# Where the state-space weights are halved and turned: from TensorE in their own stage to transfers beside the attention

**Profile.** How to read it: one execution, slowest core, us unless ns; L and a number is a source line. 1 busy time by engine, 2 the same in 40 slices (tenths; PEclk the granted TensorE clock), 3 DMA queues, 4 the chain that set the end, 5 groups by cost and what they waited for, 6 DMA issues and landing times. The chain is left out here.

```text
span 2808.0 us, 51611 instructions
## 1 busy us (share of the span) xinstructions
PE 2508.4 (89%) x15612; PEld 1321.9 (47%) x15612; DVE 1759.2 (63%) x2401; ACT 1416.4 (50%) x2068; POOL 988.3 (35%) x888
## 2 busy tenths in 40 slices
PE   6799999999999682799998999999999999999967
PEld 3344444444444231455555555554554555554543
DVE  4355555555555343687687686786785885876854
ACT  3355555555555302575465464574573763764631
POOL 1000000000000010186384483582781871862851
PEclk8899999999999895899999999999999999999988
DMA  3433433343334203233132132131231330331301
GB/s 107 141 90 90 98 94 90 89 98 93 91 89 98 87 15 23 88 130 109 34 120 93 62 118 67 64 126 57 94 116 38 115 123 13 120 123 34 113 19 45
DMA packets 205071, 239.63 MB, mean 85 GB/s; under 512 B 64512, under 2 KB 132608, under 8 KB 196800
## 3 DMA queue, kind: packets, MB, share of 16 engines
q1 hardware_dynamic: 204992, 238.77, 29.6%
HBM read 174.73 MB, written 12.85 MB: 67 GB/s over the span
## 5 line engine op out<-in xcount | busy, mean ns | idle before, releaser
L806 ACT ACTIVATE probs<-bank 128x512 f32<-128x512 f32 x512 | 304.8, 597 | 410.7 <-PE bank L731 406.0
L1143 PE MATMUL bank<-xT_hi,w_in_h 128*128 128x512 f16 x1152 | 437.7, 380 | 47.5 <-DVE conv L1447 47.5
L1447 DVE SCALAR_TENSOR_TENSOR conv<-bank,chan,conv 128x510 f32<-128x510 f32 (+2 forms) x480 | 351.9, 745 | 169.3 <-ACT conv L1309 140.7
L1143 PE MATMUL bank<-xT_lo,w_in_h 128*128 128x512 f16 x1152 | 437.1, 379 | 0.0
L1143 PE MATMUL bank<-xT_hi,w_in_l 128*128 128x512 f16 x1152 | 437.0, 379 | 0.0
L850 DVE TENSOR_REDUCE neg_max<-bank 128x2 f32<-128x512 f32 x512 | 324.2, 685 | 94.7 <-PE bank L712 94.3
L1619 POOL TENSOR_TENSOR g_t<-acum_slot,cb_diag 128x512 f32<-128x512 f32 x256 | 320.7, 1274 | 73.6 <-ACT acum_slot L1335 70.1
L677 POOL COPY vals_slot<-vals 128x80 f32 (+1 forms) x64 | 16.3, 256 | 848.8 <-PE bank L742 848.8
L1630 POOL TENSOR_TENSOR gated<-y,gate 128x512 f32 (+1 forms) x128 | 198.0, 1547 | 71.6 <-DVE y L1492 71.6
L842 DVE SCALAR_TENSOR_TENSOR q_l<-bank,q_h 128x512 f16<-128x512 f32 x128 | 87.9, 687 | 200.7 <-ACT q_h L785 200.7
L1290 PE MATMUL bank<-wout_h,gated_h 128*128 128x512 f16 x512 | 194.7, 380 | 21.2 <-DVE gated_l L1592 21.2
(11 more groups left out here) (213 smaller groups left out, 4432.6 us busy)
## 6 DMA issues: line engine op xcount, KB each, us to landing
acum_slot<-acum_rows SPq DMA_DIRECT2D x64, 1024.0 KB, 4.8
in_raw<-_L_attn_b_in_proj_w_dram SPq DMA_DIRECT2D x128, 256.0 KB, 4.5
rope_raw<-in_L_attn_a_Wq_rope_dram SPq DMA_DIRECT2D x64, 256.0 KB, 2.8
q_b<-q_h SPq DMA_DIRECT2D x128, 128.0 KB, 2.3
q_a<-q_h SPq DMA_DIRECT2D x128, 128.0 KB, 2.3
q_a<-q_l SPq DMA_DIRECT2D x128, 128.0 KB, 2.4
out_raw<-L_attn_b_out_proj_w_dram SPq DMA_DIRECT2D x64, 256.0 KB, 4.8
grow_slot<-grow_rows SPq DMA_DIRECT2D x128, 128.0 KB, 5.0
```

Of the source, the lines that this page charges most:

```text
L806: nc.scalar.activation(probs[u][:, :, :].rearrange("p e q -> p (e q)"), st_bank[u % 2][:, :], ACT.Exp, scale=EXP_SCALE).then_inc(exp_done, 1)
L1143: last = nc.tensor.matmul(b_proj[h][:, :], x, w, start=i == 0, stop=i == len(passes) - 1)
L1447: nc.vector.scalar_tensor_tensor(acc[:, :, back:], src[:, :, 0:256 - back], chan[:, ds(t0, 1), 3 - back], acc[:, :, back:], ALU.mult, ALU. ...
```

**Starting point.**

- time, median of 3 runs: 2810.81 us (2808.83 to 2813.72)
- the profiled execution's own time: 2809.74 us
- its span in the profile: 2808.0 us
- TensorE matmul busy: 2508.4 us (89%)
- VectorE busy: 1759.2 us (63%)
- ScalarE busy: 1416.4 us (50%)
- GpSimd busy: 988.3 us (35%)
- DMA moved: 239.63 MB, mean 85 GB/s

**Reference program.**

```python
x = x + attn_a(layernorm(x))     # 128 heads, content 4 wide, rotary part 64 wide, values 4 wide
x = x + ffn(layernorm(x))
x = x + attn_b(layernorm(x))     # state space
x = x + ffn(layernorm(x))

def attn_b(x):                   # INTER 8192, 128 heads of 64, 8 groups, chunks of 128
    proj = einsum('bsd,ed->bse', x, in_proj_w)          # gate 8192 | h, B, C 10240 | dt 128
    gate, hBC, dt = split(proj)
    hBC = silu(causal_conv4(hBC) + conv_b)
    ...                          # Y_diag (decay within a chunk), Y_off (state of the chunk before)
    y = Y + hs * D
    g = y * silu(gate)
    gg = g * rsqrt(mean over each of the 8 groups (g * g) + EPS)
    return einsum('bsi,oi->bso', gg * norm_w, out_proj_w)
```

**Change tried.** Beside the attention, for each of its 64 pairs, GpSimd now issues transfers that load 128 rows each of the gate and the convolved weights of one state-space pair and a 128 x 512 piece of the out-projection. GpSimd multiplies the latter by the norm's weight, ScalarE and VectorE cut both into halves, and GpSimd's transfers store the halves to DRAM. Every fourth pair the B and C weights go the same way. In the state space SyncE loads these halves with transposing DMAs, so TensorE no longer turns weights, and no engine cuts them. The projections get four banks (two for the convolved part, two for the gate). The broadcast sums have one buffer, and the differences go into decay buffers of their own, two of them, in which the weighing by C·B is also done in place. The square moves from GpSimd to ScalarE. In the attention, the scores for the maxima are spread over seven of the eight parts of a step in place of four, the turn of the maxima comes at the fourth part in place of the second, the row of maxima is moved by one DMA in place of two, and the outputs are stored by one DMA of all 128 partitions in place of four of 5.

```diff
@@ attention, SyncE
-                    for e in range(2):
-                        sp.dma_start(q_b[k % 4][MAX_ROW:MAX_ROW + 1, e, :],
-                                     neg_row[k % 2][8 * e:8 * e + 8, :]
-                                     ).then_inc(row_landed[k % 2], 16)
+                    sp.dma_start(q_b[k % 4][MAX_ROW:MAX_ROW + 1, :, :], neg_row[k % 2][:, :]
+                                 ).then_inc(row_landed[k % 2], 16)
...
+                    sp.dma_start(out_rows[ds(pr, 1)].rearrange("a p q -> (a p) q"), ot[k % 2][:, :]
+                                 ).then_inc(out_landed[k % 2], 16)
@@ attention, GpSimd
+                def load_weights(pr, k):
+                    alone(pool, m.held)
+                    pool.dma_start(pair_raw[k % 2][:, :, :], w_pairs[ds(pr, 1)].rearrange("t p z n -> (t p) z n")
+                                   ).then_inc(w_landed[k % 2], 16)
+                    pool.dma_start(out_raw[k % 2][:, :], w_out[k % 4][:, ds((pr - k % 4) * P, D)]
+                                   ).then_inc(w_landed[k % 2], 16)
...
+                def store_weights(pr, k):
+                    alone(pool, m.held)
+                    pool.dma_start(m.pair_cut[ds(pr, 1)].rearrange("t a s p n -> (t p) (a s) n"),
+                                   pair_p[k % 2][:, :, :, :].rearrange("p a s n -> p (a s) n")
+                                   ).then_inc(cut_stored[k % 2], 16)
+                    pool.dma_start(out_to[k % 4][:, :, ds((pr - k % 4) * P, D)], out_p[k % 2][:, :, :]
+                                   ).then_inc(cut_stored[k % 2], 16)
...
                 def step(pr, k):
+                    weigh_out(pr, k)
+                    if has(pr - 1):
+                        pool.wait_ge(cut_lo, pr * 2)
+                        store_weights(pr - 1, k + 3)
...
                     if has(pr + 1):
+                        pool.wait_ge(out_weighted, pr + 1)
+                        load_weights(pr + 1, k + 1)
                         value_slot(pr + 1, k + 1)
@@ attention, TensorE
+                        if u < 3 and has(pr + 1):
+                            for n in range(4 + u, 5 + u + u // 2):
+                                scores_for_max(pr + 1, k + 1, n)
+                        if u == 3 and has(pr + 1):
+                            turn_max(pr + 1, k + 1)
                         if u >= 4 and has(pr + 2):
-                            scores_for_max(pr + 2, k + 2, 2 * u - 8)
-                            scores_for_max(pr + 2, k + 2, 2 * u - 7)
-                        if u == 1 and has(pr + 1):
-                            turn_max(pr + 1, k + 1)
+                            scores_for_max(pr + 2, k + 2, u - 4)
@@ attention, ScalarE (VectorE cuts the low halves alike)
+                        if u == 3:
+                            high_pair(pr, k)
+                        if u == 4 and has(pr + 1):
+                            take_max(pr + 1, k + 1)
...
+                        if u == 6:
+                            high_out(pr, k)
@@ state space
+    def turned_pair(sp, n, k):
+        src = m.pair_cut[ds(n, 1)].rearrange("t a s p n -> (t a s p) n")
+        sp.dma_start(w_pair[k][:, :, :], src, transpose=True).then_inc(in_landed[k], 16)
...
-    b_proj, b_w, b_t, b_l, b_y, b_x, b_o = (m.bank[0:2], *m.bank[2:8])
+    b_proj, (b_t, b_l, b_y, b_x) = (m.bank[0:2], m.bank[2:4]), m.bank[4:8]
@@ state space, SyncE
+            def load_rows_and_out(g, j, k):
+                n = g * GP + j
+                sp.wait_ge(diff_done, n * 4 + CREDIT)
+                alone(sp, m.held)
+                sp.dma_start(acum[:, :, :], acum_rows[ds(n, 1)].rearrange("a e t -> (a e t)").partition_broadcast(P)
+                             ).then_inc(acum_landed, 16)
+                sp.wait_ge(off_scaled, n - 1 + CREDIT)
...
+                load_out(g, j, k)
@@ state space, TensorE, one step
                 turn_hs(g, j, k, 0, first)
                 turn_hs(g, j, k, 1, first)
                 if not first:
                     outputs(n - 1, 1 - k, 1)
...
+                    pe.wait_ge(in_landed[1 - k], (g * GP + j + k) * 8 + 16)
...
                 if ahead:
-                    multiply(0, tile, 0)
-                    multiply(0, tile, 1)
-                if beyond:
...
-                    turn(src, 0, tile + 2)
-                turn_out(g, j, k)
+                    multiply(w, order[0], 0, turn, 0)
+                    multiply(w, order[0], 0, turn, 1)
```

More of the change, by code:

```diff
@@ L23 @@
 GROUPS = 8
+B_TILE = 2 * PAIRS
 GP = PAIRS // GROUPS
@@ L573, in walk @@
         def walk(eng, step):
-            step(0, 0)
-            with eng.Fori(0, 14) as i:
+            for pr in range(5):
+                step(pr, pr % 4)
+            with eng.Fori(0, 13) as i:
                 for k in range(1, 5):
-                    step(i * 4 + k, k % 4)
+                    step(i * 4 + 4 + k, k % 4)
             for pr in range(57, PAIRS):
@@ L683, in step @@
                         value_slot(pr + 1, k + 1)
+                load_weights(0, 0)
+                load_bc(0)
                 value_slot(0, 0)
                 walk(pool, step)
+                pool.wait_ge(cut_lo, 2 * PAIRS)
+                store_weights(PAIRS - 1, PAIRS - 1)
+                for k in range(2):
+                    pool.wait_ge(cut_stored[k], 16 * PAIRS)
+                pool.wait_ge(bc_stored, 16 * 2 * GROUPS)
             @block.tensor
@@ L766, in _ @@
                 for n in range(2):
-                    for u in range(8):
+                    for u in range(8 - 4 * n):
                         scores_for_max(n, n, u)
@@ L854, in step @@
                 def step(pr, k):
-                    if has(pr + 4):
-                        cut_rope(pr + 4, k + 4)
+                    for n in range(4, 8):
+                        if has(pr + 1):
+                            maximum(pr + 1, k + 1, n)
+                        if n == 5 and has(pr + 4):
+                            cut_rope(pr + 4, k + 4)
                     if has(pr + 3):
                         queries(pr + 3, k + 3, 0)
-                    for n in range(8):
+                    low_pair(pr, k)
+                    for n in range(4):
                         if has(pr + 2):
                             maximum(pr + 2, k + 2, n)
-                        if n == 5 and has(pr + 3):
+                        if n == 2 and has(pr + 3):
                             queries(pr + 3, k + 3, 1)
+                    low_out(pr, k)
                 dve.wait_ge(neg_cleared, 2)
@@ L889, in _ @@
             def _(sp):
-                sp.dma_start(total[:, :], out_rows[:, 4, :]).then_inc(total_landed, 16)
+                rows = out_rows.rearrange("r (e b v) (h q) -> (r e) b v h q", e=2, b=2, h=2)
+                for b in range(2):
+                    sp.dma_start(total[:, :].rearrange("p (h b q) -> p h b q", h=2, b=2)[:, :, b, :],
+                                 rows[:, b, 4]).then_inc(total_landed, 16)
                 for g in range(DC):
-                    sp.dma_start(mixed[:, g, :], out_rows[32 * g:32 * g + 32, 0:4, :]).then_inc(mix_landed, 16)
-                sp.wait_ge(mix_landed, 16 * DC)
+                    for b in range(2):
+                        sp.dma_start(mixed[:, g, :].rearrange("p (h b q) -> p h b q", h=2, b=2)[:, :, b, :],
+                                     rows[32 * g:32 * g + 32, b, 0:4]).then_inc(mix_landed, 16)
+                sp.wait_ge(mix_landed, 32 * DC)
             @block.gpsimd
@@ L990, in state_space @@
     steps_k = [sb(f"steps_slot{k}", [P, 40]) for k in range(2)]
-    acum_k = [sb(f"acum_slot{k}", [P, 2, TOK]) for k in range(2)]
+    acum = sb("acum_bcast", [P, 2, TOK])
+    decay = [sb(f"decay{k}", [P, 2, TOK]) for k in range(2)]
     grow_k = [sb(f"grow_slot{k}", [P, HALF]) for k in range(2)]
@@ L1016, in state_space @@
     clip_done = sem("clip_done")
-    acum_landed = [sem(f"acum_landed{k}") for k in range(2)]
+    acum_landed = sem("acum_landed")
     grow_landed = [sem(f"grow_landed{k}") for k in range(2)]
@@ L1242, in step @@
                 if ahead:
-                    multiply(1, tile + 1, 0)
+                    multiply(w, order[1], 1, turn, 0)
                 if first:
@@ L1269, in tail @@
                 if more:
-                    multiply(1, tile + 1, 1)
+                    multiply(w_pair[0], 0, 1, turn, 1)
                 pe.wait_ge(rstd_done, g + 1)
@@ L1278, in tail @@
                 if more:
-                    turn(raw[1], 1, tile + 3)
-                    cb_products(g + 1, 1)
-                    cb_products(g + 1, 2)
+                    pe.wait_ge(off_taken, g + 2 + CREDIT)
                 pe.wait_ge(skip_added, g * 16 + 16 + CREDIT)
+                for k in range(2):
+                    pe.wait_ge(wout_landed[k], g * 64 + 64)
                 for t in range(TT):
@@ L1335, in decays, with square @@
                     nc.scalar.activation(a, a, ACT.Exp, scale=-1.0).then_inc(decay_done, 2)
```

(70 more changed lines are left out.)

405 lines of the change are left out of this document (204 added, 201 removed).

**Effect.** The edit cost 4.0% of the run time.

| | before | after |
|---|---|---|
| time, median | 2810.3 us (2808.83 to 2813.72, 4 runs) | 2922.09 us (2917.71 to 2926.5, 4 runs) |
| ratio, 95% interval | | 1.0396 (1.0376 to 1.0416) |
| span of the profiled execution | 2808.0 us | 2918.0 us |
| attention: first query projection to last product with the values | 85.1 to 961.9, 876.8 us | 85.5 to 1029.5, 944.0 us |
| from there to the first state-space projection | 178.6 us | 165.3 us |

The change is slower by 4%. The attention is 67 us longer and the state space 56 us; 13 us come back between them, where the first weights now need no turn and no cut (whether that is the reason was not tested).

The account below looks back on a forecast made before the run. The prediction took TensorE to bound the kernel where the change acts: 2811 - 100 (weight turns) - 30 (four banks) + 40 (attention transfers) = about 2720 us, range 2640 to 2830, with chances of 0.76 faster, 0.04 same, 0.20 slower.

Parts of the forecast that it names:

- 130 us in the state space: State space: about 100 us from weight turns taken off TensorE, and some 30 us from four banks.
- All on the bounding engine: State space: in-projection and out-projection weight turns leave TensorE, 15.6 us per 250 us, about 100 us over 1610 us.
- I count nothing: State space: cuts leaving VectorE and ScalarE and the square leaving GpSimd shorten chains, but those engines have slack; no gain counted.
- 0.6 us a pair: Attention: added transfers make moves land later and the maximum's row is issued later; about 40 us cost.
- 80 to 90% forecast: Attention: DMA share rises from 39.2% to near 80 to 90% with about 2 MB more a pair.
- strongest way to a slower kernel: Attention: late row of maxima holds next scores 2.5 us in 64 pairs, 160 us not 40, near 2840 us; slower 0.20.
- turning loads: State space: a load longer than a step (about 25 us) would also slow the kernel, but has a whole step to land.
- The cuts on VectorE and ScalarE: Attention: about 120 us more on VectorE's 441, much the same on ScalarE's 425; both still fit beside TensorE.
- Four banks: State space: projections wait about 50 us for a bank VectorE's taps still read; four banks give back some 30 us.

**Why the prediction was wrong.**

The forecast was 2720 us, 3% faster; the kernel takes 2922.09 us against 2810.3, 4% slower. The main cause is twofold. The transfers of the weights beside the attention cost about 100 us: with most of them cut to an eighth, and the cuts on the engines kept, the changed kernel takes 2820.9 us (one run). The squares moved to ScalarE cost about 54 us: put back on GpSimd, they bring the changed kernel to 2868.6 us. And the gain that was to pay for this, 130 us in the state space, is not there: with the squares back on GpSimd the state space takes 1620.5 us, against 1622.7 in the kernel before.

**"All on the bounding engine": the step that failed.** The prediction took TensorE, busy 92% of the state space, for its bound, and counted the whole of the weights' turns, 100 us, as gain. The size was not the error: in seven of the eight groups the turns are 106.2 us by the records. (The records overlap: a block of four is shown as 0.60 us, and the next matmul starts 0.43 us after it began. An estimate of the time that the 177 blocks held the engine is 76 us.) With 9 of the 12 turns (transposes of weights) of a step left out of the kernel before, and nothing else changed, the time is 2812.06 us against 2809.05; the 58 us taken from TensorE came back as 49 us more of waiting for GpSimd's weighing. A busy share of 92% did not say that the engine sets the pace: a step is as long as a loop through several engines, and TensorE's own work only nearly fills it. The runs fit two such loops. One goes over VectorE's differences, ScalarE's clipping, exponentials and the convolution's first tap, and VectorE's taps, its cuts of the weights and its skip, back to the differences. The other goes over differences, clipping, table load, exponentials, GpSimd's weighing, the outputs, a gate half and the product from the state. With a third of the taps left out of the kernel before, a step took 16.92 us instead of 17.05; with the product from the state also moved ahead of the gate half, 16.2 us, and the kernel 2748.55 us (one run each). One round of the first loop in the kernel before (timeline: start us, us, operation, count [idle before]); the next differences begin at 1869.46:

```profile
1852.37 3.43 DVE L1471 TENSOR_TENSOR acum_slot<-acum_slot,steps_slot 128x1024 f32<-128x1024 f32 x2
...
1855.83 1.06 ACT L1332 ACTIVATE acum_slot<-acum_slot 128x1024 f32<-128x1024 f32 x1 [0.82 <-DVE acum_slot L1471]
...
1860.11 1.43 ACT L1309 ACTIVATE conv<-bank,chan 128x512 f32<-128x512 f32 x2
...
1861.94 3.85 DVE L1447 SCALAR_TENSOR_TENSOR conv<-bank,chan,conv 128x508 f32<-128x508 f32 x5 [0.15 <-DVE conv L1447]
...
1865.71 0.68 DVE L1435 SCALAR_TENSOR_TENSOR w_in_l<-bank,w_in_h 128x512 f16<-128x512 f32 x1
1866.31 0.74 DVE L1498 SCALAR_TENSOR_TENSOR wout_l<-bank,chan,wout_h 128x512 f32 x1
```

And one round of the second loop in the changed kernel:

```profile
2345.30 4.50 DVE L1547 TENSOR_TENSOR decay<-acum_bcast,steps_slot 128x1024 f32<-128x1024 f32 x2
2346.47 2.25 POOL L1684 TENSOR_TENSOR gated<-y,gate 128x512 f32 x1
...
2349.84 1.06 ACT L1417 ACTIVATE decay<-decay 128x1024 f32<-128x1024 f32 x1 [1.16 <-DVE decay L1547]
2350.92 1.28 ACT L1420 ACT_TABLE_LOAD   x1
2352.21 2.00 ACT L1420 ACTIVATE decay<-decay 128x1024 f32<-128x1024 f32 x2
2353.35 2.49 POOL L1674 TENSOR_TENSOR decay<-decay,cb_diag 128x512 f32<-128x512 f32 x2 [4.62 <-ACT decay L1420]
...
2355.89 1.98 PE L1283 MATMUL bank<-decay,xdt 128*64 128x128 f32 x16 [2.38 <-POOL decay L1674]
...
2361.05 1.05 PE L1272 MATMUL bank<-cb_off,xdec 128*128 128x128 f32 x8
...
2362.32 0.69 DVE L1561 TENSOR_TENSOR off_scaled<-bank,grow_slot 128x512 f32<-128x512 f32 x1 [1.36 <-PE bank L1272]
...
2363.49 3.44 DVE L1547 TENSOR_TENSOR decay<-acum_bcast,steps_slot 128x1024 f32<-128x1024 f32 x2
```

Apart from the gating, which only runs beside the differences, each line up to the outputs (L1283) starts as the one before it ends or gives its first half. Then come the gate half, the product from the state (L1272), its scaling on VectorE and the next differences. This round takes 18.2 us, with a stretch of TensorE at 1.2 GHz in it; rounds without one take 15.8 or 16.83 us, against 17.05 to 17.10 before. From a group's first step to its last, seven steps, it is 113.3 us against about 117.1: half a microsecond a step is all that the whole change gains there.

**Why even the work that left VectorE gained so little.** Two of the three cuts that left VectorE in a step, 1.4 us, stood in the loop over the taps. But the differences now begin while GpSimd sums squares and gates, and the pair of them grew from 3.43 to 4.5 us. At the turn of a group, where GpSimd stands still, it takes 2.35 us; GpSimd's gating is 1.27 us alone and 2.25 us beside the differences. The steps give the price: where the differences meet less of GpSimd's work and take 3.44 us, the step is 15.8 us and not 16.8. The Trainium skill (SBUF — State Buffer, "Who interferes with whom") states that a VectorE instruction with two SBUF inputs contends with a GpSimd instruction that reads SBUF; the differences and the gating are such a pair, and the trace agrees, 4.5 us against 2.35.

**"I count nothing" for the square.** The prediction saw that the square left GpSimd and that both engines have slack, and put the move at nothing. The slack did not help, since ScalarE runs its program in order: at the end of a group the last two gated halves were ready at 2199.9 us, ScalarE squared them at 2207.5, behind the next group's convolution and gate, and the sum of squares, the root and the scaling all came later. From the last pair's step to the first product with the out-projection it was 50.90 us instead of 38.95, seven times, 84 us in all; the shorter steps gave back some of it, so that the state space is 56 us longer. With the squares back on GpSimd the stretch was 39.75 us. That run gave the square its own buffer back too, so the place in the program and the reuse of the buffer are not told apart.

**The clock.** In 1195 to 2800 us the mean granted clock was 0.96, that is 8% of the time at 1.2 GHz, where it was 0.99 before. In the steady groups each fall came after a wait of TensorE: after two of the five waits of 2.4 us in a group's steps, and after those of 2.7 to 3.8 us at its turn. The kernel before, with waits of 1.9 us at most there, had no fall. Inside a group a fall was cheap: the step with it took 18.2 us instead of 16.8, but its late differences then met less of GpSimd's work, and the next step took 15.8; the two together lost 0.3 us. At the turn it is part of the 12 us. So the lower clock followed from the waits and added to their price; no run changed it by itself.

**"0.6 us a pair" in the attention: the right mechanism, mis-sized.** The prediction counted 0.6 us a pair for transfers that land later. The share of the DMA engines rose to 0.77 to 0.80, near the 80 to 90% forecast, and the wait was for the late row of maxima, as its strongest way to a slower kernel had it. The term was put at 40 us and measured 67 (876.8 to 944.0 us). It hides more: an undisturbed pair takes 12.79 us in the changed kernel, against 13.39 before (probably by the new order of the maxima, which was not tested alone), so with the weights' transfers cut the attention takes 847.9 us, 29 less than before, and the transfers cost 96. A third of that is the place in the queue: the row stands behind a store that grew from 40 to 256 KB, and with the row issued ahead of it the attention takes 910.0 us. What remains is the load itself: the row landed in 5.1 us behind the store, in 4.1 us ahead of it, and in 2.0 us with the weights' transfers cut, though it stands behind the same store there. So the place costs only under the load.

**Right.** The turning loads did no harm: they landed in 4.3 and 4.8 us, well inside a step. The cuts on VectorE and ScalarE did fit beside the attention: with them kept and the transfers cut, it was shorter than before. Four banks ended the wait for a bank, for which 30 us were counted; but TensorE then waited for GpSimd, and the state space with the squares put back was only 2 us shorter than before. The banks were not tested alone.

**What to carry to other kernels.**

A busy share over 90% need not be the bound: before pricing work that leaves an engine, look whether its last wait is for data from a loop through other engines, and test by leaving the work out. An engine with slack still delays what stands late in its ordered program, so a small operation on the path to a group's end goes where its input is made. Transfers put beside a full stage were paid for here by its smallest, latest transfer, so such a stage needs that transfer issued early enough to land at the loaded rate.

**What the runs showed of the hardware that was not expected.**

Large transfers from a second queue raised the landing of a 4 KB row from 2.0 to 4.1 us at a DMA share of 0.82, though the queries' moves of 128 KB stayed at 2.4 us. These fall into another part of the pair: by the records of the changed kernel, the second queue took 1% of the DMA engines' time while queries were in flight, and 21% while the row was. Differences of 1024 columns took between 1.2 us (GpSimd still) and 2.25 us (GpSimd gating beside them) each. And the granted clock fell in each group of the changed kernel after a wait of TensorE of only 2.4 us, though not after each such wait.
